# Another order for the GpSimd work and the row sends of a cross-attention and mixture-of-experts kernel

## The edit

It changes how many sends of a round stand in each slot (two in each of four slots instead of 3, 1, 3, 1, and round 4 reaches slot 34), moves the shift load of the load queue behind the last query part, takes away GpSimd's wait for `shift_split` in even slots, and gives GpSimd's work in a slot another order: the gap and the sums of a round first, `mask_ctx` one slot later, the low part of the queries and `place_rows` one slot earlier.

```diff
--- before.py
+++ after.py
@@ -43,11 +43,9 @@
 RR = 3
 SEND_COUNT = {35: ((5, 3),), 36: ((5, 3),)}
 for _r in range(5):
-    for _s, _n in ((15, 3), (16, 1), (17, 3), (18, 1)):
-        SEND_COUNT[4 * _r + _s] = ((_r, _n),)
-for _s, _n in ((31, 3), (32, 3), (33, 2)):
-    SEND_COUNT[_s] = ((4, _n),)
-SEND_COUNT[34] = ((5, 2),)
+    for _s in range(15, 19):
+        SEND_COUNT[4 * _r + _s] = ((_r, 2),)
+SEND_COUNT[34] = ((4, 2), (5, 2))
 RING = 3
 TOKENS = BATCH * SEQ
 TOPK = 2
@@ -490,11 +488,11 @@
                 if g is not None:
                     load_part(g, 2, "k")
                     load_part(g, 1, "q")
-                if s:
-                    load_shift(s - 1)
                 g = feeding(s, 2)
                 if g is not None:
                     load_part(g, 2, "q")
+                if s:
+                    load_shift(s - 1)
                 g = feeding(s, 9)
                 if g is not None and g >= RING:
                     sp.wait_ge(v_done, 2 * (g - RING + 1))
@@ -713,26 +711,23 @@
                     constants()
                 if s == 6:
                     query_scale(3)
-                if s % 2 == 0 and 0 < s <= BATCH:
-                    pool.wait_ge(shift_split, 2 * s)
+                r = routing(s, 14)
+                if r is not None and r < SPLIT:
+                    top_gap(r)
+                    sum_round(r)
+                g = feeding(s, 7)
+                if g is not None:
+                    mask_ctx(g)
+                g = feeding(s, 6)
+                if g is not None:
+                    scale_rows(g)
                 g = feeding(s, 4)
                 if g is not None:
                     split_low(g, krest, kpart, k_split)
-                g = feeding(s, 8)
-                if g is not None:
-                    mask_ctx(g)
-                r = routing(s, 14)
-                if r is not None and r < SPLIT:
-                    top_gap(r)
-                g = feeding(s, 6)
-                if g is not None:
-                    scale_rows(g)
-                g = feeding(s, 2)
+                g = feeding(s, 3)
                 if g is not None:
                     split_low(g, qrest, qpart, q_split)
-                if r is not None and r < SPLIT:
-                    sum_round(r)
-                r = routing(s, 11)
+                r = routing(s, 10)
                 if r is not None:
                     place_rows(r)
                 r = routing(s, 12)
```

## The computation

```python
# x: 32 x 128 x 128, ctx: 32 x 128 x 128, mask: 32 x 128; 16 heads of width 8
def reference(x, ctx, mask, Wq, Wkv, Wc, router_w, w1, b1, w2, b2):
    x = x + cross_attention(layernorm(x), ctx, mask, mask, Wq, Wkv, Wc)
    x = x + ffn(layernorm(x), router_w, w1, b1, w2, b2)
    return x

# cross_attention: q = xn @ Wq.T, k and v from ctx @ Wkv.T;
#   att = softmax(where(mask, q k^T / sqrt(8), -1e9)); return (att @ v) @ Wc.T
# ffn, for all 4096 rows:
logits = xf @ router_w.T                       # 8 experts
top_vals, top_idx = top_k(logits, 2)
probs = softmax(top_vals)
for e in range(8):
    w = sum(where(top_idx == e, probs, 0))
    h = gelu(xf @ w1[e].T + b1[e])             # width 512
    out += w[:, None] * (h @ w2[e].T + b2[e])
```

## The kernel as it stood

| | before |
|---|---|
| median of three runs | 391.08 us |
| the profiled execution's own time | 391.08 us |
| its span in the trace | 389.3 us |
| TensorE matmul busy | 316.8 us (81%) |
| VectorE busy | 268.3 us (69%) |
| ScalarE busy | 227.8 us (59%) |
| GpSimd busy | 236.1 us (61%) |
| mean granted TensorE clock | 0.902 |
| TensorE (matmuls and weight loads of the maxima, L1014) waiting for VectorE's L1311, 30 to 190 us | 33.5 us |
| load queue waiting for ScalarE's shift copies, 30 to 190 us | 55.1 us |

### One profiled run, no edit

The page is one execution under the profiler, slowest core; times in us unless marked ns, Lnnn a source line. Parts: engine busy times, 40 slices in busy tenths (PEclk is TensorE's granted clock), DMA queues, the critical chain, the costliest instruction groups (busy, mean ns, idle before and its releaser), DMA issues.

```text
span 389.3 us, 12428 instructions
## 1 busy us (share of the span) xinstructions
PE 316.8 (81%) x3727; PEld 256.5 (66%) x3727; DVE 268.3 (69%) x834; ACT 227.8 (59%) x550; POOL 236.1 (61%) x354
## 2 busy tenths in 40 slices
PE   5444979998978898888854599999988999999850
PEld 2112556776656566665643499999967999999740
DVE  7548889989998999797727346657763454446842
ACT  1330467897968788676741366566644666665430
POOL 8679152425486867474666247878888555555560
PEclk9855599999999999898985599999999999999995
DMA  5588362756553736120101476777667777778934
GB/s 149 116 224 256 116 177 87 183 120 202 158 166 107 208 100 183 31 76 18 44 25 48 128 201 205 205 200 218 169 172 200 205 215 202 196 208 266 395 129 162
DMA packets 57119, 63.00 MB, mean 162 GB/s; under 512 B 14109, under 2 KB 40116, under 8 KB 56896
## 3 DMA queue, kind: packets, MB, share of 16 engines
q1 hardware_dynamic: 49536, 49.42, 45.6%
q0 software_dynamic: 4320, 8.47, 6.2%
q10 hardware_dynamic: 3200, 4.33, 3.5%
HBM read 37.65 MB, written 11.88 MB: 127 GB/s over the span
## 4 chain that ended last, share of the span: by engine, by line
PE 42%; DVE 23%; DMA 13%; SPq 8%; issue 5%; ACT 4%; POOL 3%; ACTq 0%; DVEq 0%; POOLq 0%
PE smax L1233 14%; PE sexp L1242 11%; DVE shift L1311 10%; PE tail L1058 5%; DMA stacks<-result_d 5%; DMA w_ring<-w_t_dram 4%; SPq L418 3%; PE smax L1014 3%; POOL dispatch_d L674 2%; PE feed L999 2%; DMA xs<-x_dram 1%; DMA kmask<-mask_dram 1%; PE heads L1101 1%; DVE shift L1317 1%; DMA stacks<-kpart 1%
## 5 line engine op out<-in xcount | busy, mean ns | idle before, releaser
L1311 DVE TENSOR_REDUCE shift<-smax 128x4 f32<-128x512 f32 x128 | 85.4, 682 | 12.0 <-PE smax L1014 10.3
L764 POOL DMA_INDIRECT result_d<-y_out,stacks x71 | 72.8, 1025 | 25.9 <-issue 25.9
L674 POOL DMA_INDIRECT dispatch_d<-rows_out,row_i x64 | 62.9, 983 | 41.7 <-DVE row_i L1446 19.7
L848 ACT ACTIVATE probs<-sexp 128x512 f32<-128x512 f32 x128 | 72.4, 599 | 22.1 <-PE sexp L1022 21.0
L1233 PE MATMUL smax<-probs,w_ring 128*128 128x128 f32 x568 | 80.5, 286 | 5.7 <-DMA w_ring<-w_t_dram 4.0
L1776 DVE TENSOR_TENSOR probs<-smax,b_cols 128x512 f32<-128x512 f32 x71 | 49.0, 690 | 42.9 <-PE smax L1233 41.8
L1233 PEld LDWEIGHTS smax<-probs,w_ring 128*128 128x128 f32 x568 | 70.5, 195 | 11.4 <-DMA w_ring<-w_t_dram 5.6
L1242 PE MATMUL sexp<-w_sb,probs 128*128 x568 | 76.3, 278 | 1.5 <-ACT probs L956 1.5
L1242 PEld LDWEIGHTS sexp<-w_sb,probs 128*128 128x128 f32 x568 | 69.3, 193 | 3.0 <-issue 2.4
L956 ACT ACTIVATE probs<-probs 128x512 f32<-128x512 f32 x71 | 44.7, 630 | 34.2 <-DVE probs L1776 33.7
L1014 PE MATMUL smax<-stacks 64*128 64x128 bf16 x512 | 47.1, 231 | 18.6 <-DVE shift L1311 15.6
(11 more groups left out here) (207 smaller groups left out, 516.3 us busy)
## 6 DMA issues: line engine op xcount, KB each, us to landing
w_ring<-w_t_dram SPq DMA_DIRECT2D x71, 256.0 KB, 3.3
stacks<-kpart SPq DMA_DIRECT2D x48, 128.0 KB
stacks<-qpart SPq DMA_DIRECT2D x42, 128.0 KB
stacks<-dispatch_d SPq DMA_DIRECT2D x71, 65.0 KB
stacks<-result_d ACTq DMA_DIRECT2D x12, 256.0 KB, 6.7
ctx<-ctx_t_dram SPq DMA_DIRECT2D x8, 256.0 KB, 3.1
w_sb<-w_t_dram SPq DMA_DIRECT2D x8, 256.0 KB
out_dram<-xs SPq DMA_DIRECT2D x8, 256.0 KB
```

Source lines behind the costliest of these rows:

```text
L674: nc.gpsimd.indirect_dma_start(out=dispatch_d, out_offset=bass.IndirectOffsetOnAxis(ap=row_i[r % RR][:, k, b:b + 1], axis=0), in_=rows_out ...
L764: nc.gpsimd.indirect_dma_start(out=result_d, out_offset=bass.IndirectOffsetOnAxis(ap=xg[r][:, D + 1:D + 2].bitcast(U32), axis=0), in_=y_ou ...
L848: nc.scalar.activation(dst, sexp[hp][:], ACT.Exp).then_inc(exp_done, 1)
L1311: nc.vector.tensor_reduce(shift4[n % 2][:, hp, 0, 4 * m:4 * m + 4], smax[hp][:], AX.X, ALU.max, negate=True).then_inc(max_taken, 1)
```

## Forecast, written ahead of the run

The prediction took VectorE and TensorE to share the limit until about 200 us. From 391.1 us it took 2 us for the freed subtractions and 1.8 us for the hand-over: 387.3 us, range 382.5 to 392.5.

## Measured

New time over old: 1.0062, so slower.

The changed kernel takes 393.45 us in the median of 20 runs (389.87 to 396.15) against 390.92 us (387.39 to 395.02, 20 runs) before. The ratio is 1.0062, 95% interval 1.0037 to 1.0089: about 2.4 us slower, where 387.3 us was forecast.

What follows compares the result with a forecast made beforehand.

Steps and rivals of the forecast that it cites:

- Step 1: At the slot's end, five periods: mask multiplication moved a slot later mostly frees VectorE's slow subtraction pair; gain 2 us.
- Step 2: Hand-over to the FFN: two round 4 sends fill GpSimd's idle time before round 5's; gain likely 1.8 us.
- Step 3: Load queue: the reordered shift load costs nothing; the queue waited 55 us and the reader comes three slots later.
- The danger named: Crowded GpSimd slot: scaled queries may reach TensorE 0.8 us late in each of five rounds, hand-over gains nothing; 395 us.

## Afterwards

### Why the prediction was wrong

**The outcome and its main cause.** The change made the kernel 2.4 us slower (ratio 1.0062, 1.0037 to 1.0089). The main cause is that GpSimd's large operations, in their new order, lie over VectorE's small operations in slots whose length VectorE sets, above all two of 1.16 us each, the mask multiplication and the low part of the queries, which moved onto the router's operations. One of these was held for 2.42 us instead of 0.18. Moved alone, the two made the kernel slower by a ratio of 1.0076 (1.0040 to 1.0112), about 3 us. With only these two put back, the changed kernel measured 1.0009 (0.9961 to 1.0057).

The traces (one execution of each kernel) carry this through all nine kernels. "Held" is the time by which VectorE's elementwise operations in slots 13 to 29 ran over their usual length, counted where it was more than 0.15 us:

| kernel | ratio | slots 13 to 29, us | held, us |
|---|---|---|---|
| new sends alone | 0.9899 | 85.0 | 2.7 |
| changed, both operations and the wait back | 0.9967 | 85.5 | 2.9 |
| before, wait taken out | 0.9964 | 86.0 | 3.7 |
| before | 1 | 87.0 | 3.1 |
| changed, both operations back | 1.0009 | 88.0 | 4.7 |
| before, both operations moved | 1.0076 | 89.9 | 5.1 |
| before, multiplication added in the router's slots | 1.0156 | 90.1 | 5.8 |
| changed | 1.0062 | 90.1 | 5.9 |
| before, the same multiplication one slot earlier | 1.0085 | 90.3 | 6.0 |

Apart from the kernel with only the wait taken out, more held time went with longer slots. In the changed kernel it is 2.8 us more held and 3.1 us longer slots than before; its ratio stays below that of the kernel with additions in the router's slots, as it gains 2.3 us at the hand-over.

**Step 1: moving the mask multiplication off the subtraction at the slot's end brings 2 us. This is the step that failed.** It was right that the small subtraction, seen at 1.05 us in one slot and at 0.18 in another, was slowed by GpSimd's mask multiplication, and right that the change would free it: in the changed kernel it took 0.17 us there. What was freed was sized well: 0.88 and 0.33 us of the pair (this subtraction and the one behind it) in slot 17, 0.83 and 0.33 in slot 21, together 2.4 us. Wrong was that the multiplication would be harmless "a slot later, behind a send": the sum had no term for what it meets in the router's slots, and nothing at all for the low part of the queries. The timeline of the kernel before showed eleven VectorE operations of the same kind in slot 17, at 0.15 to 0.23 us each. In the changed kernel the router's operations in slots 13, 17, 21 and 25 were held for 5.9 us in all (2.42 us instead of 0.19 in the worst place). Slot 17 can be added up: 6.98 us, less 0.88 and 0.33 of the freed pair, plus 2.23 of the held router operation, is 8.00; measured 8.09. The four slots cost 3.3 us where 2 us had been counted as gain, a miss of over 5 us.

**Step 2: the hand-over gains about 1.8 us.** Right in mechanism, and somewhat small. Two sends of round 4 now fill GpSimd's idle time ahead of round 5, and from round 4's first send to round 5's last it took 24.0 us instead of 26.4. With the new number of sends in each slot as the only edit the kernel took 388.01 us against 391.83, ratio 0.9899 (0.9858 to 0.9939). The 2.4 us of the hand-over are the least gain in that interval. Slots 13 to 29 were 2.0 us shorter too, but 1.5 us of it lie in slot 26 (4.07 us against 5.57), which was as short in the kernel with only GpSimd's wait taken out; how much of it the sends bring stays open.

**Step 3: the later shift load costs nothing.** Not tested by itself. With the two operations and GpSimd's dropped wait put back, and the sums first, the rows placed earlier and the shift load later still in place, the ratio was 0.9967 (0.9926 to 1.0008) and slots 13 to 29 took 85.5 us, against 0.9899 and 85.0 us with the new sends alone. So these three parts together cost 0.5 us of those slots and no more than the intervals allow.

**What does not add up.** The two operations alone and the sends alone multiply to 1.0076 times 0.9899, which is 0.9975, and the whole change measured 1.0062. That is 3.4 us more than the two account for, and more than the intervals explain easily. The traces point at the missing wait, which seems to act otherwise with the new order than alone.

**The danger named.** The prediction's losing case had the scaled queries reach TensorE late, for 395 us. The time came near it, but by another way: GpSimd's slot was crowded as it said, yet no matmul waited longer for the scaled queries. TensorE's waits for them in the first 190 us were 3.4 and 1.8 us at the longest, against 3.6 and 2.8 before. VectorE paid, by blocked operations of its own.

**The lost wait.** The change also took away GpSimd's wait for VectorE's subtractions in even slots, to which the forecast gave no price. Taken out alone it cost nothing that the runs show: 391.61 us against 392.24, ratio 0.9964 (0.9925 to 1.0004). In the new order it looks like a second cause. With both operations put back and the wait still missing the ratio was 1.0009 (0.9961 to 1.0057), with the wait back too 0.9967 (0.9926 to 1.0008); slots 13 to 29 took 88.0 and 85.5 us, with 4.7 and 2.9 us held. The intervals overlap, so this second cause is read from one trace of each and not shown by the times.

**How the blocking works, as the runs show it.** With a GpSimd multiplication added to the kernel before, on constants and for nobody's use, a router operation that began 0.17 us ahead of it ran in 0.17 us, and the next one, begun 0.04 us behind it, took 1.04 us, ending with it. Row maxima, which read the matmul results in PSUM, kept their 0.68 us under such a multiplication. Five of these additions made the kernel slower by a ratio of 1.0156 (1.0063 to 1.0248). Added one slot earlier, the multiplication itself met nothing, but delayed two other operations onto the subtraction at the slot's end, which took 2.04 us; that kernel was slower too, by a ratio of 1.0085 (1.0034 to 1.0136). Its time therefore doesn't separate the clash from the added GpSimd time itself; the trace does. Not only operations with two tensor inputs were held: with both operations put back, `index<-ratio`, which reads one tensor, took 1.07 us instead of 0.17 under the low part of the queries.

For operations with two inputs the Trainium skill says the same under "SBUF — State Buffer", section "Who interferes with whom": VectorE and GpSimd share one pair of ports of SBUF, the on-chip memory, which a VectorE instruction with two SBUF inputs needs against a GpSimd instruction that reads SBUF, and the one that comes second waits until the first is through. By that rule the stretched router operations (two SBUF inputs) and the untouched maxima (input in PSUM) are what is to be expected, and the traces agree, with 1.04 us behind one operation. Behind two operations that follow each other at once they show up to 2.42 us. There the record of the waiting operation begins 0.09 us ahead of the first of the two, still under its predecessor's, so which of them came first the trace can't say.

**The clock.** Behind the 2.42 us stall, in which TensorE stood idle for 2.20 us, TensorE's granted clock was at the lower level, 1.2 GHz, for 3.4 us from 116.5 us on; in the kernel before it stayed at 2.4 GHz there. Over all executions of a kernel the mean granted clock was lower where the stalls were longer: 0.910 with the new sends alone and 0.886 with the addition in the router's slots, beside 0.902 for the kernel before; 0.897 with the two operations moved alone, beside 0.903. How much of the time is the clock's own share was not separated.

### What to carry to other kernels

Before an operation of GpSimd that reads SBUF is moved, list VectorE's small operations on SBUF, those with two inputs above all, in the slot it leaves and in the slot it enters, and price a clash by the rest of the GpSimd operation's length, or by up to both lengths where two stand back to back. GpSimd's slack (61% busy here) doesn't make its order free. A change of several parts can hide a gain: the sends' new spread was worth a ratio of 0.9899 by itself, and the order and the dropped wait that came with it gave all of that back and more. And the operation that was slow before is not the only one to look at after a repair: with the two operations put back, the long stalls of the router operation went and others, of 1.07 and 1.03 us, stood elsewhere.

### What the runs showed of the hardware that was not expected

A VectorE operation that waits for GpSimd's current operation can be held over the next one too, if that follows at once: for 2.42 us in the changed kernel, 2.11 us with the two operations moved alone and 2.04 us with the multiplication added one slot earlier, against lengths of 1.16 us each. It isn't always so. In slot 13 of the changed kernel the same router operation met the same pair, was let in between the two after 0.49 us, and its successor waited for the second. VectorE, then GpSimd:

```profile
92.09 0.49 DVE L1383 SCALAR_TENSOR_TENSOR tmp<-logits,top 128x32 f32<-128x32 f32 x1
92.62 1.08 DVE L1389 SCALAR_TENSOR_TENSOR tmp<-tmp,iota 128x32 f32<-128x32 f32 x1
```

```profile
91.38 1.16 POOL L581 TENSOR_TENSOR ctx_m<-ctx,kmask 128x512 f32<-128x512 f32 x1 [2.78 <-DMA kmask<-mask_d]
92.50 1.16 POOL L606 TENSOR_TENSOR qpart<-qrest,qpart 128x512 bf16<-128x512 f32 x1
```

What decides between the two is not shown. Where a copy of rows followed the mask multiplication in the kernel before, the waiting operation was let in at once: 1.05 us for it, and only the next subtraction waited for the copy, 0.45 us. And an operation of 128x16 elements can take as long as one of 128x512, when it comes second.
